# A time-mixing recurrence laid out by feature, with its normalisation moved from VectorE to ScalarE and GpSimd

### What is the reference?

```
def _layernorm(x, axis=-1, eps=1e-05):
    m = jnp.mean(x, axis=axis, keepdims=True)
    v = jnp.var(x, axis=axis, keepdims=True)
    return (x - m) / jnp.sqrt(v + eps)

def _L1_attn_ref(x, time_w, time_mix_k, time_mix_v, time_mix_r, Wk, Wv, Wr, Wo):
    xx = jnp.pad(x, ((0, 0), (1, 0), (0, 0)))[:, :-1]
    xk = x * time_mix_k + xx * (1.0 - time_mix_k)
    xv = x * time_mix_v + xx * (1.0 - time_mix_v)
    xr = x * time_mix_r + xx * (1.0 - time_mix_r)
    k = jnp.exp(jnp.clip(xk @ Wk, -60.0, 30.0))
    v = xv @ Wv
    r = xr @ Wr
    sum_k = jnp.cumsum(k, axis=1)
    kv = k * v
    W = jnp.where(d >= 0, time_w[jnp.clip(maxlen - 1 - d, 0, maxlen - 1)], 0.0)
    wkv = jnp.einsum('tu,buc->btc', W, kv)
    rwkv = jax.nn.sigmoid(r) * wkv / sum_k
    return rwkv @ Wo

h = h + _L0_ffn_ref(_layernorm(h, axis=-1), ...)
h = h + _L1_attn_ref(_layernorm(h, axis=-1), ...)
h = h + _L1_ffn_ref(_layernorm(h, axis=-1), ...)
```

### What does the change do?

In the time-mixing stage the receptances are multiplied out with features on the partitions (two batches of 64 features make 128 partitions, 186 columns of positions). The two running sums are multiplied with keys and products as the stationary operand, so that they too come out as 128x186. Denominator, reciprocal and quotient are 128x186 instead of 93x256, and the transposes of the quotients with their copy are gone. Centring and scaling on VectorE are gone for the groups normalised in this stage (3rd of the time mixing to 2nd of the MLPs): GpSimd makes two more small operations for a group (minus the mean, and the shift), and ScalarE applies scale and shift in one activation for each of the four batches. Statistics are taken six groups ahead instead of four. All engines have new orders, in the stage and where it meets its neighbours, and the last stage uses other PSUM banks.

```diff
+    def root_and_shift(self, pool, g, p):
...
+        self.nc.gpsimd.tensor_tensor(k.vareps[:, p, :], k.var[:, p, :], k.eps[:, :], ALU.add).then_inc(n.eps, 1)
+
+        n.two_ago(pool, lambda m: m.xn, g, lambda h: h + 1)
+        self.nc.gpsimd.tensor_tensor(k.negmean[:, p, :], k.both[:, p, :, 0], k.neghalf[:, :], ALU.mult).then_inc(n.nm, 1)
+        pool.wait_ge(n.eps, g + 1)
+        self.nc.gpsimd.tensor_tensor(k.rstd[:, p, :], k.vareps[:, p, :], k.neghalf[:, :],
+                                     ALU.pow).then_inc(n.rstd, 1)
+        pool.wait_ge(n.rstd, g + 1)
+        pool.wait_ge(n.nm, n.shifted(g))
+        self.nc.gpsimd.tensor_tensor(k.shift[:, p, :], k.negmean[:, p, :], k.rstd[:, p, :], ALU.mult).then_inc(n.xc, 1)
+
+    def normalise_by_scalar(self, act, g, p):
...
+        act.wait_ge(n.xc, g + 1)
+
+        n.two_ago(act, lambda m: m.lo, g, lambda h: h + 1)
+        for b in range(GB):
+            last = self.nc.scalar.activation(k.xn[:, p, b, :], k.H[:, rows(g, b), :].rearrange("t b e -> t (b e)"), ACT.Identity,
+                                             bias=k.shift[:, p, b:b + 1], scale=k.rstd[:, p, b:b + 1])
+        last.then_inc(n.xn, 1)
...
+            for b in range(GB):
+                for m, (at, w) in enumerate(terms):
+                    last = nc.tensor.matmul(bank[KV + p][0:T, b * 128:(b + 1) * 128], xt[:, p, b, at:at + T],
+                                            w[:, 0:2 * D], start=m == 0, stop=m == 3)
...
+            for m, (at, w) in enumerate(terms):
+                for h in range(2):
+                    last = nc.tensor.matmul(bank[R + p][h * D:(h + 1) * D, 0:2 * T], w[:, 2 * D:3 * D],
+                                            batches[:, h, :, at:at + T], start=m == 0, stop=m == 3)
...
-            nc.tensor.matmul(bank[SUM + p][0:T, 0:GB * D], k.time[:, :], kv[:, p, :, :].rearrange("p b e -> p (b e)"),
-                             start=True, stop=True)
...
+            for m, (x, w) in enumerate(((kv, k.time[:, :]), (ek, k.c("tri")[0:T, :]))):
+                for s in range(2):
+                    last = nc.tensor.matmul(bank[SUM + p][:, (2 * m + s) * T:(2 * m + s + 1) * T],
+                                            x[:, p, 2 * s:2 * s + 2, :].rearrange("p b e -> p (b e)"), w,
+                                            start=True, stop=True)
...
         def steps(i, p):
             q = 1 - p
+            receptances(i + 1, q)
+            output(i - 1, q)
+            keys_values(i + 2, p)
+            columns(i + 3, q)
+            sums(i + 1, q)
...
         def steps(i, p):
             q = 1 - p
+            exp_receptances(i + 1, q)
+            exp_keys(i + 2, p)
+            columns(i + 3, q)
+            normalise(i + 5, q)
+            copy_values(i + 3, q)
...
         def steps(i, p):
+            root(i + 5, 1 - p)
+            low(i + 4, p)
+            multiply(i + 2, p)
...
         def steps(i, p):
             q = 1 - p
-            n.stats(dve, i + 4, p)
-            n.aggregate(dve, i + 4, p, (0,))
-            n.centre(dve, i + 4, p)
-            n.aggregate(dve, i + 4, p, (1,))
...
+            moments(i + 5, q, (2,))
+            n.stats(dve, i + 6, p)
+            denominators(i, p)
+            n.aggregate(dve, i + 6, p, (0,))
+            inverses(i, p)
+            n.aggregate(dve, i + 6, p, (1,))
+            quotients(i, p)
+            add(i - 1, q)
             clip(i + 2, p)
-            n.scale(dve, i + 4, p)
```

More of the change, by code:

```diff
@@ L1493, in kvr @@
-    def kvr(q, which):
-        return bank[KVR + q][0:T, 0:6 * D].rearrange("p (b n e) -> p b n e", b=2, n=3)[:, :, which, :]
-    def tensor(pe):
+    er = k.sb("t_exp_r", [128, 2, 2 * T])
+    den = k.sb("t_den", [128, 2 * T])
+    inv = k.sb("t_inv", [128, 2 * T])
+    rw = k.sb("t_rw", [128, 2, 2 * T])
+    KV, R, SUM, XB, OUT = 0, 2, 4, 6, 7
+    bank = k.bank
+    (s_xt, s_kvm, s_rm, s_raw, s_clip, s_er, s_v, s_kv, s_sum, s_den, s_inv, s_rw, s_out) = (
+        k.sem("t_" + x) for x in ("x_columns", "keys_values", "receptances", "exps_raw", "exps_clipped", "exp_r",
+                                  "v_copied", "kv", "sums", "denominators", "inverses", "rw", "outputs"))
@@ new lines, in mix_time, with key_or_value, columns, keys_values @@
+    terms = [(1, k.hi["kvra"]), (1, k.lo["kvra"]), (0, k.hi["kvrb"]), (0, k.lo["kvrb"])]
+    def key_or_value(p, which):
+        return bank[KV + p][0:T, :].rearrange("p (b n e) -> p b n e", b=GB, n=2)[:, :, which, :]
+    def tensor(pe):
+        def columns(g, p):
+            if not exists(g):
+                return
+            wait(pe, s_xt, g)
+            n.turn(pe, g, p, k.half(XB))
+        def keys_values(g, p):
+            if not exists(g):
+                return
+            pe.wait_ge(s_xt, g + 1)
+            wait(pe, s_raw, g - 1)
+            wait(pe, s_v, g - 1)
+            for b in range(GB):
+                for m, (at, w) in enumerate(terms):
+                    last = nc.tensor.matmul(bank[KV + p][0:T, b * 128:(b + 1) * 128], xt[:, p, b, at:at + T],
+                                            w[:, 0:2 * D], start=m == 0, stop=m == 3)
+            last.then_inc(s_kvm, 1)
+        def receptances(g, p):
+            if not exists(g):
+                return
+            pe.wait_ge(s_xt, g + 1)
+            wait(pe, s_er, g - 1)
+            batches = xt[:, p, :, :].rearrange("p (s h) t -> p h s t", h=2)
+            for m, (at, w) in enumerate(terms):
+                for h in range(2):
+                    last = nc.tensor.matmul(bank[R + p][h * D:(h + 1) * D, 0:2 * T], w[:, 2 * D:3 * D],
+                                            batches[:, h, :, at:at + T], start=m == 0, stop=m == 3)
+            last.then_inc(s_rm, 1)
@@ new lines, in sums, with output, steps @@
+            last.then_inc(s_sum, 1)
+        def output(g, p):
+            if not exists(g):
+                return
+            pe.wait_ge(s_rw, g + 1)
+            wait(pe, n.added, g)
+            for s in range(2):
+                last = nc.tensor.matmul(bank[OUT][0:T, s * 128:(s + 1) * 128], rw[:, p, s * T:(s + 1) * T],
+                                        k.c("wo"), start=True, stop=True)
+            last.then_inc(s_out, 1)
+        def steps(i, p):
+            q = 1 - p
+            receptances(i + 1, q)
[3 more added lines that the diff above has]
+            sums(i + 1, q)
@@ new lines, in tensor, with scalar, exp_receptances, exp_keys @@
+        return steps, columns, keys_values, receptances, sums
+    def scalar(act):
+        def exp_receptances(g, p):
+            if not exists(g):
+                return
+            act.wait_ge(s_rm, g + 1)
+            wait(act, s_den, g - 1)
+            nc.scalar.activation(er[:, p, :], bank[R + p][:, 0:2 * T], ACT.Exp, scale=-1.0 / WS1).then_inc(s_er, 1)
+        def exp_keys(g, p):
+            if not exists(g):
+                return
+            act.wait_ge(s_kvm, g + 1)
+            wait(act, s_clip, g - 1)
+            nc.scalar.activation(raw[:, p, :, :], key_or_value(p, 0), ACT.Exp, scale=1.0 / WS1).then_inc(s_raw, 1)
+        def copy_values(g, p):
+            if not exists(g):
+                return
+            act.wait_ge(s_kvm, g + 1)
+            wait(act, s_kv, g - 1)
+            nc.scalar.activation(v[:, p, :, :], key_or_value(p, 1), ACT.Copy, scale=1.0 / WS1).then_inc(s_v, 1)
+        def columns(g, p):
+            if not exists(g):
+                return
+            act.wait_ge(n.tr, g + 1)
+            wait(act, s_rm, g - 1)
+            nc.scalar.activation(xt[:, p, :, 1:TE], k.turned(XB), ACT.Copy).then_inc(s_xt, 1)
+        def normalise(g, p):
+            n.normalise_by_scalar(act, g, p)
+            n.high_by_scalar(act, g, p)
+        def steps(i, p):
+            q = 1 - p
+            exp_receptances(i + 1, q)
[3 more added lines that the diff above has]
+            copy_values(i + 3, q)
+        return steps, exp_receptances, exp_keys, copy_values, columns, normalise
@@ L1526, in turn_quotients @@
-        def turn_quotients(g, p):
-            if not exists(g):
-                return
-            pe.wait_ge(s_rw, g + 1)
[L1531 to L1545, removed]
-                                        k.c("wo"), start=True, stop=True)
-            last.then_inc(s_out, 1)
@@ L1592, in gpsimd @@
[L1592 to L1604, removed]
+            pool.wait_ge(s_clip, g + 1)
+            pool.wait_ge(s_v, g + 1)
@@ L1615, in clip, with denominators, inverses @@
                                     ALU.min, ALU.max).then_inc(s_clip, 1)
+        def denominators(g, p):
+            if not exists(g):
+                return
+            dve.wait_ge(s_sum, g + 1)
+            dve.wait_ge(s_er, g + 1)
+            wait(dve, s_inv, g)
+            nc.vector.scalar_tensor_tensor(den[:, :], er[:, p, :], 1.0, bank[SUM + p][:, 2 * T:4 * T], ALU.add,
+                                           ALU.mult).then_inc(s_den, 1)
+        def inverses(g, p):
+            if not exists(g):
```

(89 more changed lines are left out.)

165 lines of the change are left out of this document (59 added, 106 removed).

### Where does the old version spend its time?

How to read it: one execution, slowest core, us unless ns; L and a number is a source line. 1 busy time by engine, 2 the same in 40 slices (tenths; PEclk the granted TensorE clock), 3 DMA queues, 4 the chain that set the end, 5 groups by cost and what they waited for, 6 DMA issues and landing times.

```text
span 1067.8 us, 38755 instructions
## 1 busy us (share of the span) xinstructions
PE 950.6 (89%) x11908; PEld 738.2 (69%) x11908; DVE 884.5 (83%) x3328; ACT 755.4 (71%) x1971; POOL 489.2 (46%) x946
## 2 busy tenths in 40 slices
PE   3699888888988999999999999977777799999997
PEld 1366666655666888999999999856666556666664
DVE  0878999998996878888788888699999788888885
ACT  0488888888875888888787887734444467777774
POOL 1656666666652233333333333255555444445442
PEclk9599999999987999999999999999999899999999
DMA  5800000000001322223222232200000000000000
GB/s 196 262 7 7 2 1 0 0 0 0 1 2 31 89 59 69 76 58 86 58 66 79 58 85 62 60 1 1 0 0 1 1 10 16 15 16 15 14 15 20
DMA packets 17988, 41.15 MB, mean 39 GB/s; under 512 B 5190, under 2 KB 8806, under 8 KB 17126
## 3 DMA queue, kind: packets, MB, share of 16 engines
q1 hardware_dynamic: 17344, 40.17, 13.0%
q10 hardware_dynamic: 576, 0.13, 0.1%
HBM read 36.34 MB, written 3.43 MB: 37 GB/s over the span
## 4 chain that ended last, share of the span: by engine, by line
PE 60%; ACT 14%; issue 13%; DVE 9%; DVEq 1%; DMA 1%; POOL 1%; ACTq 0%; SPq 0%; POOLq 0%
PE bank L1281 15%; PE bank L1298 14%; PE bank L1738 5%; PE bank L614 4%; PE bank L1717 3%; DVE stats L223 2%; PE bank L1748 2%; PE bank L680 2%; ACT a_q L781 2%; ACT m_wt L1214 1%; ACT a_e L810 1%; PE bank L1065 1%; PE bank L1783 1%; PE bank L405 1%; PE bank L657 1%
## 5 line engine op out<-in xcount | busy, mean ns | idle before, releaser
L1354 ACT ACTIVATE e_hidden<-bank,consts 128x372 f32<-128x372 f32 x512 | 264.5, 568 | 72.8 <-PE bank L1281 69.4
L1298 PE MATMUL bank<-e_hidden,consts 128*64 128x186 f32 x2048 | 211.5, 322 | 0.0
L1281 PE MATMUL bank<-x_columns,w_hi 128*64 128x372 f16 x1024 | 171.5, 323 | 0.0
L1281 PE MATMUL bank<-x_columns,w_lo 128*64 128x372 f16 x1024 | 171.3, 323 | 0.0
L261 POOL TENSOR_TENSOR var_eps<-variances,eps 93x4 f32<-93x4 f32 x128 | 37.5, 293 | 284.3 <-DVE variances L249 284.0
L1298 PEld LDWEIGHTS bank<-e_hidden,consts 128*64 128x64 f32 x2048 | 156.2, 137 | 7.7
L316 POOL TENSOR_TENSOR norm_parts<-normed,norm_parts 93x256 f16<-93x256 f32 x128 | 86.2, 673 | 114.6 <-DVE norm_parts L298 111.3
L265 POOL TENSOR_TENSOR rstd<-var_eps,neghalf 93x4 f32<-93x4 f32 x128 | 129.0, 1008 | 10.0
L1399 DVE SCALAR_TENSOR_TENSOR e_weighed<-bank,consts,e_weights 128x186 f32<-128x186 f32 x192 | 70.1, 407 | 44.7 <-PE bank L1298 42.4
L223 DVE BATCH_NORM_STATS2 stats<-residual 93x6 f32 (+1 forms) x512 | 86.4, 209 | 19.9 <-DMA residual<-tokens 19.5
L872 POOL TENSOR_TENSOR a_kmask<-a_k,consts 128x752 f32<-128x752 f32 x64 | 91.6, 1449 | 6.1 <-ACT a_k L770 5.6
(11 more groups left out here) (218 smaller groups left out, 2598.1 us busy)
## 6 DMA issues: line engine op xcount, KB each, us to landing
e_weights<-weights_by_expert SPq DMA_DIRECT2D x128, 186.0 KB, 3.7
pixels<-in_x SPq DMA_DIRECT2D x4, 1536.0 KB, 8.5
out<-residual SPq DMA_DIRECT2D x32, 93.0 KB
residual<-in_txt SPq DMA_DIRECT2D x2, 1232.0 KB
consts<-in_f SPq DMA_DIRECT2D x1, 2418.5 KB, 23.4
weights_by_expert<-e_wt SPq DMA_DIRECT2D x64, 5.8 KB
consts<-in_f SPq DMA_DIRECT2D x1, 500.5 KB, 3.7
residual<-tokens SPq DMA_DIRECT2D x12, 32.0 KB, 2.3
```

Source lines behind the costliest of these rows:

```text
L1281: last = nc.tensor.matmul(bank[HB + c % AHEAD][s * D:(s + 1) * D, 0:N], w[:, c * 128 + s * D:c * 128 + (s + 1) * D], xt[:, p, 0:N], start= ...
L1298: last = nc.tensor.matmul(of_pair(YB + j % 2)[s * D:(s + 1) * D, e, :], w2[:, c, :], hid[:, c % RING, s * HALF:(s + 1) * HALF], start=c % ...
L1354: nc.scalar.activation(hid[:, c % RING, :], bank[HB + c % AHEAD][:, 0:N], ACT.Gelu, bias=b1[:, c:c + 1], scale=1.0 / WS0).then_inc(s_g, 1)
```

### How long did it take before?

| | before |
|---|---|
| median of three executions | 1068.63 us (1065.71 to 1069.45) |
| the profiled execution, time | 1069.56 us |
| the profiled execution, span of the trace | 1067.8 us |
| busy over the span: PE, DVE, ACT, POOL | 950.6, 884.5, 755.4, 489.2 us |
| reciprocals of the stage, first to last start | 700.7 to 844.4 us |

### What was predicted before the run?

The prediction took VectorE to bound the kernel where the change acts: a group's period falling from 4.53 to 3.35 us over 32 groups saves 38 us, so 1068.6 - 38 gives 1031 us, between 1017 and 1047 us 8 times in 10.

### Faster or slower?

The kernel now needs 4.2% less time.

The changed kernel took 1022.35 us (1021.53 to 1025.28, four runs) against 1068.87 us (1065.71 to 1069.45) of the kernel before: ratio 0.9576, 95% interval 0.9549 to 0.9602, 46.5 us between the medians. The profiled executions have spans of 1023.5 and 1067.8 us, 44.3 us apart.

A forecast was written before the change was run, and what follows sets the result against it.

The forecast's parts named there:

- What leaves VectorE there leaves the path that sets the end: Time-mixing stage: VectorE, busy 39.24 of 40 us, bounds the kernel, so 1.30 us less work for a group shortens it.
- The strongest way to the other side: Normalisation chain crossing GpSimd and ScalarE twice, serial within one step: 4.9 us a group, kernel 1080 us; slower 0.03.
- VectorE's 1.30 us less for a group: Time-mixing stage: reciprocal saves 0.46 us, denominator and quotient 0.17, centring and scaling 0.67; 3.2 us of work remain.
- The sum of 38 us: Whole stage: period from 4.53 to 3.35 us over 32 groups saves 38 us; nothing reckoned for the meetings of stages.
- The other engines: Work for a group: GpSimd 3.0 to 3.3 us, TensorE 2.9, ScalarE 2.1 plus about 0.7 less a copy; GpSimd level with VectorE.

### Why was the prediction right in size, and where its reasoning failed?

**The main cause.** The stage's mean period fell from 4.64 to 3.27 us, which is 42.4 of the 44.3 us between the profiled executions. Two things came together: less work on VectorE, and a new layout with new orders, in which a loop between TensorE and ScalarE that had closed within each step is gone. With centring and scaling put back on VectorE in the changed kernel, VectorE was busy for 40.00 of 40 us, a steady step took 4.01 us instead of 3.34 and the kernel 1041.7 us, 19.4 us more. With the same two passes taken from VectorE in the kernel before, it took 1069.76 us, ratio 1.0008. So VectorE's work counts in full in the new kernel, and taking it away gives nothing in the old one. TensorE's own work for a group, 3.12 us from one output product to the next, is close behind in the new kernel. How much of the gain is the layout (it has no turned quotients and no copy of them) and how much the orders was not parted.

**"What leaves VectorE there leaves the path that sets the end": this step failed.** The prediction read it from VectorE's 39.24 of 40 busy us against 29.69 for TensorE. A busy share tells that an engine is full, not that nothing else is as long. The kernel before also had a loop of 4.54 us in each step: TensorE's product, sums and turned quotients, ScalarE's copy of them with the exponentials queued behind, the next group's columns, the next product. With 70 of 256 columns left out of denominator, reciprocal and quotient as well as ScalarE's normalisation, the old order took 1065.04 us at a period of 4.61 us, VectorE at 30.15 of 40. With that loop cut by three moved operations in the kernel before, and all of VectorE's work left (one of the moves made it 0.18 us longer), the kernel took 1075.2 us and its chain of waits stayed on VectorE: neither bound gives way alone. The signs were in the trace before: each product waited 0.76 us for the columns, each copy of the quotients over 1.5 us for TensorE, both once in each step. For the change as a whole the step came true, because the same change also removed that loop. The prediction gave no term to that; on this point its agreement with the measured time is luck. The Trainium skill, in Perfetto Trace Analysis, section Identifying the Most-Contended Engine, advises to optimise the engine with the highest occupancy first. Here that engine was the right one for the whole change, but by itself it was worth nothing in the kernel before, and the measurement decides.

**The strongest way to the other side was real, but elsewhere.** The prediction named the chain of power, shift, normalisation, high part and low part, serial within a step, at 4.9 us. In the new order it is spread over two steps and did not bind. In the old order with ScalarE's normalisation and the 70 columns left out it did: when the TensorE loop had been cut by three moved operations, the kernel took 1059.54 us, the period was 4.43 us and that chain was 4.3 to 4.5 us long. With it cut as well the kernel took 1055.44 us, held at 4.2 us by a third loop (product of keys and values, sums, denominator, reciprocal, clip).

**VectorE's 1.30 us less for a group: right.** Predicted 3.2 us of work and 3.35 us of period; the steady period measured 3.34 us, the reciprocal 1.22 us from start to start (1.21 predicted), the quotient 0.26 us (0.24 predicted).

**The sum of 38 us: 8 us too small.** The steady steps hold 1.26 x 31 = 39.1 us of the gain: the period before was read as 4.53 us from one step, where four in a row have a mean of 4.60, and one period of the 32 does not exist. The rest stands at the end of the stage, for which the prediction reckoned nothing. Before, the last period took 6.17 us and the way from the last reciprocal to the last addition 10.3 us; after, the last four periods took 2.33 to 3.04 us and the way out 7.1 us. That makes 3.3 us in the periods and 3.2 us behind them.

**The clock may have a part in it.** Before, TensorE stood idle for 2.08 us up to 841.3 us, and from 840 to 850 us its granted clock was 0.52, nearly all of the time the lower of its two levels (1.2 and 2.4 GHz); the two sums took 1.16 and 1.06 us there, 0.60 and 0.59 us in a steady step. On the way out the granted clock was 0.69 and the way took 10.3 us. After, it was 1.00 and the way took 7.1 us; with centring and scaling put back on VectorE 1.00 and 7.1 us; with the statistics one group less ahead 0.79 and 8.3 us. In these four profiles the way out follows the clock. No run changed the clock alone, so its share of the 3.2 us isn't shown.

**The other engines: ScalarE was the term that was mis-sized.** Busy time for a group, with the steady period of 3.34 us after, is 39.41 / 40 x 3.34 = 3.3 us on VectorE, 3.1 on TensorE (2.9 predicted), 3.0 on ScalarE and 2.8 on GpSimd (3.0 to 3.3 predicted, with waits). So it was TensorE, not GpSimd, that ended nearly level with VectorE. For ScalarE the prediction had 2.1 us plus 0.7 for four activations less a copy; the four took 1.43 us together, 0.44 us each and one every 0.33 us, for 64 elements a partition. The Trainium skill, ScalarE: Activation LUTs, section What ACT_TABLE_LOAD costs, gives 186 ns and 0.833 ns an element for an activation, 93 ns more for each of scale and bias that comes from a tile, and 93 ns of overlap with the next. By it one takes an estimated 425 ns and starts 332 ns after the one before; the trace agrees.

**The look-ahead has a price of its own.** With the statistics of group i+5 made whole in step i instead of those of i+6, the changed kernel took 1034.04 us, 11.7 more, and a steady step 3.79 us instead of 3.34. The chain there stays on VectorE, where three small operations in a row, of which each needs the last, start 0.19 us apart instead of 0.08. The prediction gave the look-ahead no term. How much is the distance and how much this mixing isn't known.

**What stays open.** New layout and new order were not parted. In the old layout, with ScalarE's normalisation and the 70 columns left out, one loop after the other was cut by order alone, and each time the forecast of about 1036, 1038 and 1042 us was missed by 17 to 36 us; the best took 1055.44 us. The last (one more instruction moved, the clip ahead of variance and denominator) took 1077.84 us, because it closed a loop through VectorE, GpSimd and ScalarE of 4.9 us. So it isn't shown that order alone would free the old layout, nor that it couldn't.

### What carries over to other kernels?

Before an engine is relieved in a software pipeline, follow the chain of waits of one step on the engines that are not full: a chain that comes back to its start within one step is a second bound, and relief of the full engine stops at it. Count how many steps each loop spans before one instruction is moved: cutting one loop here brought out the next, and one move closed a new one. Take a period as a mean over several steps, reckon the ends of the stage by themselves, and count a small activation by its fixed part.

### What did the runs show of the hardware that was not expected?

An activation of 93x64 with scale and bias from tiles took 0.44 us and kept ScalarE for 0.33 us, while one of 93x256 with constant scale and no bias tile, from PSUM, took 0.38 us and kept it for 0.27 us (763.44 to 763.71 us in the changed kernel). The second reads PSUM and the first SBUF; the high part of 93x256, which reads SBUF and has no operand from a tile either, took 0.42 us. So four times the elements took no longer than 64 elements with two operands from tiles.

Small VectorE operations of 4 elements started 0.08 us apart where they were independent and 0.19 us apart where each needed the one before. For such an operation the wait on its neighbour, 0.11 us, costs more than the 0.08 us that it keeps the engine otherwise. An independent operation can stand in such a gap for nothing: in the kernel before, the variance between a denominator and its reciprocal left the reciprocal 0.45 us behind the denominator, and with the variance moved away it was 0.45 us still.
